# A graph layer in steps of 512 edges, with 64-row matmuls for the edge features

## The chip, the cores and the metric

One Trainium2 chip, of which the program uses one core. TensorE, VectorE, ScalarE, GpSimd and the DMA queues run side by side and wait for one another by semaphores. The metric is the device time of one execution in microseconds; the result is a median over several executions.

## The reference, cut to what matters

A message-passing layer on 6250 nodes of 256 features and 106250 edges of 64 features, sorted by target node, with a residual and two layer norms. All is float32.

```python
ei = concat([x[src], edge_attr], -1)                 # 106250 x 320
core = maximum(ei @ W1 + b1, 0) @ W2 + b2            # 106250 x 256
gate = sigmoid(ei @ Wg + bg)
agg = segment_sum(gate * core, dst, 6250)
out = layernorm(agg + x) * gamma + beta
return layernorm(x + out)
```

## The kernel before, in words

The node part of both linear layers is worked out once: a first stage makes `node_table`, 6250 rows of 512 numbers (`x @ W1 + b1` and `x @ Wg + bg`), with TensorE. Then the edge loop, which is nearly all of the time, runs over 832 tiles of 128 edges, taken as 416 pairs of two tiles, and four pairs are a group (8 tiles, 1024 edges). A last stage adds the residual and does the two norms.

Float32 products are made of two parts: a number is split into a rounded part (`_hi`) and the rest (`_lo`), and products of parts are added up in PSUM. That is why ScalarE copies (`h_hi`, `m_hi`) and VectorE subtracts (`h_lo`, `m_lo`).

What a pair of tiles goes through, and on which engine:

- GpSimd issues one indirect DMA per tile (L782), which gathers the 128 rows of `node_table` into a slot of `gat`, a ring of 16 slots. It waits until the slot's last reader is done. Per group it issues an addition of a window's sums into `node_sum` (L795).
- TensorE transposes the gathered hidden part into PSUM (`transpose_gathered`, L499, for two pairs at a time), adds the edge features' part to it (`front`, L512), adds the edge features' part to the gate (L519), multiplies by W2 (`core`, L532, 12 matmuls), and sums the messages per node with a 0/1 matrix `sel` (`segment`, L547). Its order is written out: transposes, `front` of pair k, `core` of pair k-1, `segment` of pair k-3.
- ScalarE copies the gathered gate part into PSUM (`seed_gate`, L367) and the bias b2 (`seed_core`, L370), and makes `h_hi` (L394), `m_hi` (L374), `gate` (L404) and, per group, `win_sum` (L382).
- VectorE makes `h_lo` (L663), `sel` (L669), `msg` (L638), `m_lo` (L642) and splits the edge features (L650, L654).

Edge features have 64 rows only, half of TensorE's 128. `ea_st` stacks `_hi` on partitions 0 to 63 and `_lo` on 64 to 127, and the weights `we_hi` and `we_lo` stand twice, on both halves, so that two full-height matmuls give all four products of the parts.

In PSUM, `ps_h`, `ps_g` and `ps_c` (hidden units, gate, core) have two banks each, one per pair in turn (`p = j % 2`):

```python
ps_h = [bank[i][:, :].rearrange("p (c e) -> p c e", c=2) for i in (0, 1)]
...
for c in range(2):
    for w in (we_hi, we_lo):
        mm = nc.tensor.matmul(ps_h[p][:, c, :], w[:, c * P:(c + 1) * P], ea, start=False, ...)
```

## Time and profile before

| what | value |
|---|---|
| median of 3 runs | 1564.63 us (1564.02 to 1566.09) |
| the profiled execution | 1566.01 us, its span 1564.2 us |
| mean granted clock of TensorE in the span | 0.959 |
| TensorE busy | 1422.5 us, 91% of the span |
| VectorE, ScalarE, GpSimd busy | 1311.8, 1191.4, 1140.2 us |
| edge loop, first gather to last window addition | 106.6 to 1466.1 us |

Busy is the time in which an engine has an instruction at work. Matmuls overlap, so a busy TensorE may still have room, and the distance from one matmul's start to the next one's tells more. A granted clock of 1.00 is 2.4 GHz. GpSimd's instructions here only issue DMAs; their transfers run on.

### The profile page before, as it was taken

The numbers are of one execution on the slowest core, as the hardware profiler recorded it, in microseconds if no ns is written. First come the engines' busy times: TensorE is split into PE (matmuls) and PEld (weight loads), VectorE is DVE, ScalarE is ACT, GpSimd is POOL, SyncE is SP. The second block draws the span as 40 slices with busy tenths as digits, with TensorE's granted clock in tenths as the row PEclk, the third lists the DMA queues.
The fourth block names the chain that finished last, engine by engine and source line by source line (L and its number), as shares of the span: only waits on it lengthen the run. The fifth ranks groups of instructions, "written<-read, shape, count | busy, mean of one in ns | idle before, by whom it ended". The sixth has DMA issues, their size and how long they took to land.

```text
span 1564.2 us, 39580 instructions
## 1 busy us (share of the span) xinstructions
PE 1422.5 (91%) x11948; PEld 1404.8 (90%) x11948; DVE 1311.8 (84%) x2847; ACT 1191.4 (76%) x2330; POOL 1140.2 (73%) x980
## 2 busy tenths in 40 slices
PE   4969999999999999999999999999999999999300
PEld 3749999999999999999999999999999999999300
DVE  2538888888888888888888888888888888888697
ACT  1118888888888888888888888888888888888466
POOL 1437777777777777777777777777777777777464
PEclk9979999999999999999999999999999999999655
DMA  6977777777777777777777777777777777777563
GB/s 228 334 238 200 196 193 188 192 194 191 194 193 193 194 193 192 193 194 194 193 193 194 194 192 194 194 193 194 194 193 192 194 193 192 192 192 192 178 202 119
DMA packets 117599, 307.61 MB, mean 197 GB/s; under 512 B 20518, under 2 KB 36347, under 8 KB 117453
## 3 DMA queue, kind: packets, MB, share of 16 engines
q0 software_dynamic: 81536, 231.80, 56.7%
q1 hardware_dynamic: 35741, 75.22, 14.5%
q10 hardware_dynamic: 288, 0.26, 0.1%
q14 instruction: 28, 0.23, 0.1%
q8 instruction: 6, 0.10, 0.0%
HBM read 274.21 MB, written 39.39 MB: 200 GB/s over the span
## 4 chain that ended last, share of the span: by engine, by line
PE 89%; DVE 6%; DMA 2%; SPq 2%; ACT 1%; issue 0%; POOL 0%; ACTq 0%; POOLq 0%; DVEq 0%
PE bank L532 38%; PE bank L512 14%; PE bank L519 13%; PE bank L547 13%; PE bank L499 8%; PE bank L483 3%; DVE n_bn L718 2%; DVE n_nm L746 2%; DMA node_table<-n_sum 1%; DVE n_sum L756 1%; SPq L254 0%; DVE n_mv L728 0%; ACT n_sum L448 0%; DMA gat<-node_table,src_idx 0%; SPq L261 0%
## 5 line engine op out<-in xcount | busy, mean ns | idle before, releaser
L782 POOL DMA_INDIRECT gat<-node_table,src_idx x832 | 887.1, 1066 | 273.5 <-issue 252.6
L532 PE MATMUL bank<-w_hi,h_lo 128*128 128x256 f32 x1664 | 471.7, 283 | 0.0
L532 PE MATMUL bank<-w_lo,h_hi 128*128 128x256 f32 x1664 | 471.6, 283 | 0.0
L532 PE MATMUL bank<-w_hi,h_hi 128*128 128x256 f32 x1664 | 471.6, 283 | 0.0
L394 ACT ACTIVATE h_hi<-bank 128x512 fp32r<-128x512 f32 x416 | 248.5, 597 | 227.2 <-PE bank L512 227.2
L663 DVE SCALAR_TENSOR_TENSOR h_lo<-bank,h_hi 128x512 fp32r<-128x512 f32 x416 | 287.9, 692 | 155.4 <-ACT h_hi L394 149.1
L532 PEld LDWEIGHTS bank<-w_hi,h_lo 128*128 128x128 f32 x1664 | 320.1, 192 | 0.0
L532 PEld LDWEIGHTS bank<-w_lo,h_hi 128*128 128x128 f32 x1664 | 319.8, 192 | 0.0
L532 PEld LDWEIGHTS bank<-w_hi,h_hi 128*128 128x128 f32 x1664 | 319.7, 192 | 0.0
L642 DVE TENSOR_TENSOR m_lo<-msg,m_hi 128x512 fp32r<-128x512 f32 x416 | 281.7, 677 | 1.4 <-ACT m_hi L374 1.4
L638 DVE TENSOR_TENSOR msg<-bank,gate 128x512 f32<-128x512 f32 x416 | 281.3, 676 | 1.5 <-PE bank L532 1.5
L374 ACT ACTIVATE m_hi<-msg 128x512 fp32r<-128x512 f32 x416 | 259.3, 623 | 2.2 <-DVE msg L638 2.2
L367 ACT ACTIVATE bank<-gat 128x512 f32<-128x512 f32 x416 | 251.1, 604 | 0.0
L370 ACT ACTIVATE bank<-b_b 128x512 f32<-128x512 f32 x416 | 250.7, 603 | 0.0
L404 ACT ACTIVATE gate<-bank 128x512 f32<-128x512 f32 x416 | 245.3, 590 | 0.3 <-PE bank L519 0.3
L512 PE MATMUL bank<-ea_st,we_hi 128*128 128x256 f32 x832 | 231.7, 301 | 0.0
L547 PE MATMUL bank<-m_hi,sel 128*128 128x256 f32 x832 | 217.7, 283 | 1.4 <-DVE m_lo L642 1.3
L519 PE MATMUL bank<-we_hi,ea_st 128*128 128x256 f32 x832 | 218.0, 284 | 0.7 <-ACT bank L367 0.7
L547 PE MATMUL bank<-m_lo,sel 128*128 128x256 f32 x832 | 218.0, 284 | 0.0
L519 PE MATMUL bank<-we_lo,ea_st 128*128 128x256 f32 x832 | 217.6, 283 | 0.0
L512 PE MATMUL bank<-ea_st,we_lo 128*128 128x256 f32 x832 | 216.7, 282 | 0.0
L795 POOL DMA_INDIRECT node_sum<-win_sum,sum_idx x104 | 169.3, 1628 | 47.7 <-ACT bank L367 26.5
(66 smaller groups left out, 2271.4 us busy)
## 6 DMA issues: line engine op xcount, KB each, us to landing
ea_raw<-in_eaT SPq DMA_DIRECT2D x208, 128.0 KB
gat<-node_table,src_idx POOLq DMA_INDIRECT x832, 3.8
node_table<-n_sum SPq DMA_DIRECT2D x48, 256.0 KB, 6.9
n_x<-in_x SPq DMA_DIRECT2D x16, 384.0 KB, 3.7
n_sum<-node_sum SPq DMA_DIRECT2D x16, 384.0 KB, 3.9
out<-n_sum SPq DMA_DIRECT2D x16, 384.0 KB, 2.4
x_raw<-in_xT SPq DMA_DIRECT2D x6, 896.0 KB, 10.2
node_sum<-in_x SPq DMA_DIRECT2D x6, 896.0 KB
```

Of the source, the lines that this page charges most:

```text
L367: nc.scalar.activation(ps_g[j % 2], gat[:, t:t + 2, H:], ACT.Copy).then_inc(g_seeded, 1)
L370: nc.scalar.activation(ps_c[j % 2], b2_b[:], ACT.Copy).then_inc(c_seeded, 1)
L374: nc.scalar.activation(m_hi[:, p], msg[:, p], ACT.Copy).then_inc(mhi_done, 1)
L394: nc.scalar.activation(h_hi[:, p], ps_h[p], ACT.Relu).then_inc(hhi_done, 1)
L512: mm = nc.tensor.matmul(ps_h[p][:, c, :], w[:, c * P:(c + 1) * P], ea, start=False, stop=(c == 1 and w is we_lo), skip_group_check=True)
L519: mm = nc.tensor.matmul(ps_g[p][:, t, :], ea[:, t * P:(t + 1) * P], w[:, H:], start=False, stop=(w is we_lo), skip_group_check=True)
L532: mm = nc.tensor.matmul(ps_c[p][:, t, :], a[:, p, c, t * P:(t + 1) * P], b[:, c, :], start=False, stop=(t == 1 and i == len(terms) - 1), s ...
L547: mm = nc.tensor.matmul(ps_sum, sel[:, j, t, :], m[:, p, t, :], start=(j == 0 and t == 0 and m is m_hi), stop=(j == PPG - 1 and t == 1 and ...
L638: nc.vector.tensor_tensor(msg[:, p], ps_c[p], gate[:, p], ALU.mult).then_inc(msg_done, 1)
L642: nc.vector.tensor_tensor(m_lo[:, p], msg[:, p], m_hi[:, p].bitcast(F32), ALU.subtract).then_inc(mlo_done, 1)
L663: nc.vector.scalar_tensor_tensor(out=h_lo[:, p], in0=ps_h[p], scalar=0.0, in1=h_hi[:, p].bitcast(F32), op0=ALU.max, op1=ALU.subtract).then ...
L782: nc.gpsimd.indirect_dma_start(gat[:, slot, :], None, node_table, bass.IndirectOffsetOnAxis(ap=src_idx[:, col:col + 1], axis=0)).then_inc( ...
```

## The change

The step of the edge loop becomes a quad, four tiles (512 edges); there are 208. A quad's hidden units, gate and core lie in two banks each, with no second buffer (`ps_hb`, `ps_gb`, `ps_cb`); ScalarE and VectorE work on 1024 columns per instruction. `msg`, `m_hi` and `m_lo` have one buffer too. Groups for the window sums are of three quads (12 tiles, 70 groups instead of 104), with `win_sum` twice. The ring of gathered rows has 24 slots, with one semaphore per quad.

The edge features of a quad's first two tiles lie on partitions 0 to 63, those of the other two on 64 to 127. `_hi` and `_lo` are tensors of their own (`ea_hi`, `ea_lo`), each split once at 128 rows. `front` runs three products of parts (the product of the two `_lo` parts is left out), each as two matmuls of 64 rows, one per half, into different banks.

TensorE's order is: transposes of quad q, `segment` of q-3, `front` of q, `core` of q-1.

```diff
-TPG = 8
-PPG = TPG // 2
-GROUPS = -(-E // (TPG * P))
-TILES = GROUPS * TPG
-PAIRS = GROUPS * PPG
-GE = TPG * P
-HALF = GE // 2
+TPQ = 4
+QPG = 3
+QE = TPQ * P
+TPG = TPQ * QPG
+WE = TPG * P
+GE = QE
+QUADS = GROUPS = -(-E // QE)
+TILES = QUADS * TPQ
+WINS = -(-QUADS // QPG)
+RING = 2 * QPG
+BLOCKS = QUADS // RING
+TAIL = QUADS - BLOCKS * RING
+USES = [-(-(QUADS - s) // RING) for s in range(RING)]
...
-        bank = [ctx.enter_context(nc.psum_tensor(f"bank{i}", [P, 512], F32)) for i in range(8)]
-        ps_h = [bank[i][:, :].rearrange("p (c e) -> p c e", c=2) for i in (0, 1)]
-        ps_g = [bank[i][:, :].rearrange("p (t f) -> p t f", t=2) for i in (2, 3)]
-        ps_c = [bank[i][:, :].rearrange("p (t f) -> p t f", t=2) for i in (4, 5)]
-        ps_sum = bank[6][:, 0:H]
-        ps_misc = bank[7]
+        def ps(name, banks):
+            return ctx.enter_context(nc.psum_tensor(name, [P, banks, 512], F32))
+        ps_hb, ps_gb, ps_cb = ps("ps_hb", 2), ps("ps_gb", 2), ps("ps_cb", 2)
+        ps_sb, ps_mb = ps("ps_sb", 1), ps("ps_mb", 1)
+        ps_h = ps_hb[:].rearrange("p a (c e) -> p a c e", c=2)
+        ps_g = ps_gb[:].rearrange("p a (t f) -> p (a t) f", t=2)
+        ps_c = ps_cb[:].rearrange("p a (t f) -> p (a t) f", t=2)
+        ps_sum = ps_sb[:, 0, 0:H]
+        ps_misc = ps_mb[:, 0, :]
...
-        ea_raw = sb("ea_raw", [DE, 2, HALF])
-        ea_st = sb("ea_st", [P, PPG, 2 * P], F32R)
-        h_hi = sb("h_hi", [P, 2, 2, 2 * P], F32R)
-        h_lo = sb("h_lo", [P, 2, 2, 2 * P], F32R)
-        gate = sb("gate", [P, 2, 2, H])
-        msg = sb("msg", [P, 2, 2, H])
-        m_hi = sb("m_hi", [P, 2, 2, H], F32R)
-        m_lo = sb("m_lo", [P, 2, 2, H], F32R)
-        sel = sb("sel", [P, PPG, 2, WIN], F32R)
-        win_sum = sb("win_sum", [P, H])
+        ea_raw = sb("ea_raw", [P, 2, QPG, 2 * P])
+        ea_hi = sb("ea_hi", [P, 2, 2 * P], F32R)
+        ea_lo = sb("ea_lo", [P, 2, 2 * P], F32R)
+        h_hi = sb("h_hi", [P, 2, 2, 2, 2 * P], F32R)
+        h_lo = sb("h_lo", [P, 2, 2, 2, 2 * P], F32R)
+        gate = sb("gate", [P, 2, TPQ, H])
+        msg = sb("msg", [P, TPQ, H])
+        m_hi = sb("m_hi", [P, TPQ, H], F32R)
+        m_lo = sb("m_lo", [P, TPQ, H], F32R)
+        sel = sb("sel", [P, 2, TPQ, WIN], F32R)
+        win_sum = sb("win_sum", [P, 2, H])
...
-        gat = sb("gat", [P, SLOTS, 2 * H])
+            grp_i = early.enter_context(nc.sbuf_tensor("grp_i", [WINS, WE], I32))
+        gat = sb("gat", [P, RING, TPQ, 2 * H])
...
+                def load_ea(g, h, n=QPG):
+                    for a in range(2):
+                        sp.dma_start(ea_raw[a * DE:(a + 1) * DE, h, 0:n],
+                                     eaT[bass.ds(g * QPG, n), :, a * 2 * P:(a + 1) * 2 * P].rearrange(
+                                         "q d e -> d q e")).then_inc(ea_loaded[h], 16)
+                def load_next(g, h, n=QPG):
+                    sp.wait_ge(ea_lo_done, ps * QUADS + (g - 1) * QPG)
+                    load_ea(g, h, n)
...
+            def seed_gate(ps, b, i):
+                q = ps * QUADS + (b * RING + i)
+                b, i = (b, i) if i < RING else (b + 1, 0)
+                act.wait_ge(gathered[i], (ps * USES[i] + b) * 64 + 64)
+                nc.scalar.activation(ps_g, gat[:, i, :, H:], ACT.Copy).then_inc(g_seeded, 1)
+            def seed_core(q, first=False):
+                if not first:
+                    act.wait_ge(msg_done, q)
+                nc.scalar.activation(ps_c, b2_b[:], ACT.Copy).then_inc(c_seeded, 1)
...
+            def act_cycle(ps, b, i, n=2 * RING, last=False):
+                q = ps * QUADS + (b * RING + i)
+                if n >= 1:
+                    seed_core(q - 1, first=n == 1)
+                act.wait_ge(h_ready, q + 1)
+                if n >= 2:
+                    act.wait_ge(core_ready, q - 1)
+                nc.scalar.activation(h_hi[:, i % 2], ps_h, ACT.Relu).then_inc(hhi_done, 1)
+                if n >= RING - 1 and i % QPG == QPG - 1:
+                    copy_sum(q - QPG, ps * WINS + (b * 2 + i // QPG - 1), (i // QPG + 1) % 2, first=n < RING + QPG)
+                if n >= 2:
+                    msg_high(q - 2, first=n == 2)
+                act.wait_ge(g_ready, q + 1)
+                if n >= 2:
+                    act.wait_ge(msg_done, q - 1)
+                nc.scalar.activation(gate[:, i % 2], ps_g, ACT.Sigmoid).then_inc(gate_done, 1)
+                if not last:
+                    act.wait_ge(gate_done, q + 1)
+                    seed_gate(ps, b, i + 1)
...
-            def front(k, gc, j):
-                p = j % 2
-                pe.wait_ge(ea_lo_done, k + 1)
-                ea = ea_st[:, j, :]
...
+            TERMS = ((ea_hi, we_hi), (ea_hi, we_lo), (ea_lo, we_hi))
+            def front(q, p):
+                pe.wait_ge(ea_lo_done, q + 1)
                 for c in range(2):
-                    for w in (we_hi, we_lo):
-                        mm = nc.tensor.matmul(ps_h[p][:, c, :], w[:, c * P:(c + 1) * P], ea, start=False,
-                                              stop=(c == 1 and w is we_lo), skip_group_check=True)
+                    for n, (ea, w) in enumerate(TERMS):
+                        for half in range(2):
+                            rows = slice(half * DE, half * DE + DE)
+                            mm = nc.tensor.matmul(ps_h[:, half, c, :], w[rows, c * P:(c + 1) * P], ea[rows, p, :],
+                                                  start=False, stop=(c == 1 and n == 2), skip_group_check=True)
                 mm.then_inc(h_ready, 1)
-                pe.wait_ge(g_seeded, k + 1)
+                pe.wait_ge(g_seeded, q + 1)
                 for t in range(2):
-                    for w in (we_hi, we_lo):
-                        mm = nc.tensor.matmul(ps_g[p][:, t, :], ea[:, t * P:(t + 1) * P], w[:, H:],
-                                              start=False, stop=(w is we_lo), skip_group_check=True)
+                    for n, (ea, w) in enumerate(TERMS):
+                        for half in range(2):
+                            rows = slice(half * DE, half * DE + DE)
+                            mm = nc.tensor.matmul(ps_g[:, half * 2 + t, :], ea[rows, p, t * P:(t + 1) * P], w[rows, H:],
+                                                  start=False, stop=(n == 2), skip_group_check=True)
                 mm.then_inc(g_ready, 1)
...
-            def pe_group(ps, half, odd, first=False):
-                gc = ps * GROUPS + (half * 2 + odd)
-                for j in range(PPG):
-                    k = gc * PPG + j
-                    if first and j < 2:
-                        transpose_gathered(ps, half, odd, k, (j,), first)
-                    elif j % 2 == 0:
-                        transpose_gathered(ps, half, odd, k, (j, j + 1), first)
-                    front(k, gc, j)
-                    if not first or j >= 1:
-                        core(k - 1, (j - 1) % PPG)
-                    if not first or j >= 3:
-                        segment(k - 3, gc if j >= 3 else gc - 1, (j - 3) % PPG, first)
...
+            def pe_cycle(ps, b, i, n=RING):
+                q = ps * QUADS + (b * RING + i)
+                transpose_gathered(ps, b, i, q, first=n == 0)
+                if n >= 3:
+                    segment(q - 3, (i + 1) % 2, ps * WINS + (b * 2 + (i // QPG - 1)), i % QPG, first=n == 3)
+                front(q, i % 2)
+                if n >= 1:
+                    core(q - 1, (i + 1) % 2)
...
-            def dve_group(ps, g, first=False, last=False):
-                gc = ps * GROUPS + g
-                for j in range(PPG):
-                    k, p = gc * PPG + j, j % 2
-                    dve.wait_ge(hhi_done, k + 1)
-                    nc.vector.scalar_tensor_tensor(out=h_lo[:, p], in0=ps_h[p], scalar=0.0, in1=h_hi[:, p].bitcast(F32),
-                                                   op0=ALU.max, op1=ALU.subtract).then_inc(hlo_done, 1)
-                    if not first:
-                        dve.wait_ge(seg_done, k - 3)
-                    rel = dst_rel[:, bass.ds(g * TPG + 2 * j, 2)]
-                    nc.vector.tensor_tensor(sel[:, j], iota_row[:, None, :].to_broadcast([P, 2, WIN]),
-                                            rel[:, :, None].to_broadcast([P, 2, WIN]), ALU.is_equal).then_inc(sel_ready, 1)
-                    ahead = (gc + (j + 2) // PPG, (j + 2) % PPG) if j < 2 or not last else None
-                    if ahead:
-                        ea_high(*ahead)
-                    if not first or j >= 2:
-                        msg_low(k - 2, p)
-                    if not first or j >= 1:
-                        message(k - 1, (j - 1) % 2)
-                    if ahead:
-                        ea_low(*ahead)
...
+            def dve_cycle(ps, b, i, n=RING, last=False):
+                o = b * RING + i
+                q, p = ps * QUADS + o, i % 2
+                if n >= 2:
+                    message(q - 2, p, first=n == 2)
+                if not last:
+                    h, j = (i + 1) // QPG % 2, (i + 1) % QPG
+                    g = ps * (WINS // 2) + (b if i + 1 < RING else b + 1)
+                    ea_high(q + 1, 1 - p, g, h, j, first=n == 0)
+                if n >= 2:
+                    select(q - 2, p, dst_rel[:, bass.ds(o * TPQ - 2 * TPQ, TPQ)], first=n <= 3)
+                if not last:
+                    ea_low(q + 1, 1 - p, h, j)
+                hidden_low(q, p)
+                if n >= 2:
+                    msg_low(q - 2)
...
+            def gather(ps, o):
+                i, use = o % RING, o // RING
+                if use > 0:
+                    pool.wait_ge(h_ready, ps * QUADS + (o - RING + 1))
+                    pool.wait_ge(g_seeded, ps * QUADS + (o - RING + 1))
+                    pool.wait_ge(gathered[i], ps * (64 * USES[i]) + 64 * use)
                     waited()
-                for t in range(2 * j, 2 * j + 2):
-                    col, slot = g * TPG + t, odd * TPG + t
+                for t in range(TPQ):
+                    col = o * TPQ + t
                     nc.gpsimd.indirect_dma_start(
-                        gat[:, slot, :], None, node_table,
-                        bass.IndirectOffsetOnAxis(ap=src_idx[:, col:col + 1], axis=0)).then_inc(gathered[slot], 16)
+                        gat[:, i, t, :], None, node_table,
+                        bass.IndirectOffsetOnAxis(ap=src_idx[:, col:col + 1], axis=0)).then_inc(gathered[i], 16)
...
+                for o in range(QUADS):
+                    gather(ps, o)
+                    if o >= RING + 5 and (o - RING - 5) % QPG == 0:
+                        add_sum(ps, (o - RING - 5) // QPG)
```

On TensorE, in the loop, this is `front` of one pair before the change (in the names, `ea_st` are the stacked features, `bank` any PSUM bank; L512 hidden units, L519 gate; L532 is the first row of `core`):

```order
L512 MATMUL bank<-ea_st,we_hi 128x256 [waits ea_lo_done]
L512 MATMUL bank<-ea_st,we_lo 128x256
L512 MATMUL bank<-ea_st,we_hi 128x256
L512 MATMUL bank<-ea_st,we_lo 128x256
L519 MATMUL bank<-we_hi,ea_st 128x256 [waits g_seeded]
L519 MATMUL bank<-we_lo,ea_st 128x256
L519 MATMUL bank<-we_hi,ea_st 128x256
L519 MATMUL bank<-we_lo,ea_st 128x256
L532 MATMUL bank<-w_hi,h_hi 128x256 [waits hlo_done,c_seeded]
```

and this is the part of `front` of one quad in the changed kernel that makes the hidden units, and the beginning of its gate (`x2` are the two halves):

```order
L537 MATMUL ps_hb<-ea_hi,we_hi 128x256 [waits ea_lo_done]
L537 MATMUL ps_hb<-ea_hi,we_hi 128x256
L537 MATMUL ps_hb<-ea_hi,we_lo 128x256 x2
L537 MATMUL ps_hb<-ea_lo,we_hi 128x256 x2
L537 MATMUL ps_hb<-ea_hi,we_hi 128x256 x2
L537 MATMUL ps_hb<-ea_hi,we_lo 128x256 x2
L537 MATMUL ps_hb<-ea_lo,we_hi 128x256 x2
L546 MATMUL ps_gb<-we_hi,ea_hi 128x256 [waits g_seeded]
L546 MATMUL ps_gb<-we_hi,ea_hi 128x256
L546 MATMUL ps_gb<-we_lo,ea_hi 128x256 x2
```

Eight full-height matmuls per pair, 16 for four tiles, have become 24 of 64 rows, which stand in twos; behind them come 24 rows of `core` instead of 12.

On VectorE, this is a pair's cycle in the loop before the change (`h_lo` of the pair, `m_lo` of two pairs earlier, `msg` of the one before):

```order
L663 SCALAR_TENSOR_TENSOR h_lo<-bank,h_hi 128x512 [waits hhi_done]
L667 REGISTER_ALU
L669 ISA [waits seg_done]
L669 TENSOR_TENSOR sel<-iota_row,dst_rel 128x256
L649 ISA
L650 CAST ea_st<-ea_raw 64x256 [waits ea_loaded1]
L641 REGISTER_ALU
L642 TENSOR_TENSOR m_lo<-msg,m_hi 128x512 [waits mhi_done]
L638 TENSOR_TENSOR msg<-bank,gate 128x512 [waits gate_done,core_ready]
L653 REGISTER_ALU
L654 TENSOR_TENSOR ea_st<-ea_raw,ea_st 64x256 [waits ea_hi_done]
```

and this a quad's cycle in the changed kernel (`msg`, `sel` and `m_lo` of two quads earlier, the features of the next quad, `h_lo` of this one):

```order
L662 REGISTER_ALU [waits gate_done,core_ready]
L663 TENSOR_TENSOR msg<-ps_cb,gate 128x1024 [waits mlo_done]
L676 CAST ea_hi<-ea_raw 128x256 [waits g_ready]
L686 REGISTER_ALU
L687 ISA [waits seg_done]
L687 TENSOR_TENSOR sel<-iota_row,dst_rel 128x512
L679 REGISTER_ALU
L680 TENSOR_TENSOR ea_lo<-ea_raw,ea_hi 128x256 [waits ea_hi_done]
L692 REGISTER_ALU
L693 SCALAR_TENSOR_TENSOR h_lo<-ps_hb,h_hi 128x1024 [waits hhi_done]
L667 TENSOR_TENSOR m_lo<-msg,m_hi 128x1024 [waits mhi_done]
```

`msg` has moved to the front of the cycle and `h_lo` near its end, `m_lo` comes last and waits for `m_hi` of the same quad; and `msg` now waits for the `m_lo` before it, since it has one buffer.

## Rows read from the trace of the kernel before

**Rows 1.** the page's busy shares, and TensorE's loop by stretches (start:end, length, busy us and instructions of each engine, granted clock, DMA share, GB/s).

```profile
PE 1422.5 (91%) x11948; PEld 1404.8 (90%) x11948; DVE 1311.8 (84%) x2847; ACT 1191.4 (76%) x2330; POOL 1140.2 (73%) x980
...
800.00:1000.00 200.00, 200.00 (x1738) 200.00 (x1737) 175.99 (x373) 166.05 (x326) 157.64 (x140) 1.00 0.73 192
```

**Rows 2.** the chain of waits near the loop's end: start us, us, what.

```profile
1443.38 0.64 PE bank L499 x8
1444.01 0.54 PE bank L512 x4
1444.55 0.48 PE bank L519 x4
1445.03 1.44 PE bank L532 x12
1446.47 0.48 PE bank L547 x4
...
1449.83 0.63 PE bank L499 x8
```

**Rows 3.** groups by line, of core's matmuls: busy us, mean ns | idle before.

```profile
L532 PE MATMUL bank<-w_hi,h_lo 128*128 128x256 f32 x1664 | 471.7, 283 | 0.0
```

**Rows 4.** groups by line and form, VectorE and ScalarE.

```profile
L663 DVE SCALAR_TENSOR_TENSOR h_lo<-bank,h_hi 128x512 fp32r<-128x512 f32 x416 | 287.9, 692 | 155.4 <-ACT h_hi L394 149.1
...
L654 DVE TENSOR_TENSOR ea_st<-ea_raw,ea_st 64x256 fp32r<-64x256 f32 x416 | 174.5, 419 | 13.0
...
L650 DVE CAST ea_st<-ea_raw 64x256 fp32r<-64x256 f32 x416 | 116.1, 279 | 6.6 <-DMA ea_raw<-in_eaT 6.5
...
L382 ACT ACTIVATE win_sum<-bank 128x256 f32<-128x256 f32 x104 | 39.9, 383 | 1.7 <-PE bank L547 1.7
...
L591 DVE TENSOR_TENSOR wtab_lo<-wtab_raw,wtab_hi 128x1024 fp32r<-128x1024 f32 x1 | 1.2, 1225 | 8.9 <-ACT wtab_hi L347 8.9
...
L347 ACT ACTIVATE wtab_hi<-wtab_raw 128x1024 fp32r<-128x1024 f32 x1 | 1.1, 1056 | 6.1 <-DMA wtab_raw<-in_wg 6.1
```

**Rows 5.** GpSimd's timeline: start us, us, engine, line, work [idle before].

```profile
113.14 0.95 POOL L782 DMA_INDIRECT gat<-node_table,src_idx  x1 [0.30 <-issue]
114.40 0.95 POOL L782 DMA_INDIRECT gat<-node_table,src_idx  x1 [0.30 <-issue]
...
707.73 1.63 POOL L795 DMA_INDIRECT node_sum<-win_sum,sum_idx  x1 [0.30 <-ACT bank L367]
...
713.82 1.34 POOL L782 DMA_INDIRECT gat<-node_table,src_idx  x1 [0.30 <-issue]
...
720.64 1.63 POOL L795 DMA_INDIRECT node_sum<-win_sum,sum_idx  x1 [0.30 <-ACT bank L367]
722.58 0.98 POOL L782 DMA_INDIRECT gat<-node_table,src_idx  x1 [0.31 <-issue]
```

**Rows 6.** VectorE's timeline in the same stretch.

```profile
713.66 0.68 DVE L642 TENSOR_TENSOR m_lo<-msg,m_hi 128x512 fp32r<-128x512 f32 x1
714.27 0.68 DVE L638 TENSOR_TENSOR msg<-bank,gate 128x512 f32<-128x512 f32 x1
```

**Rows 7.** the chain of waits at the end of the edge loop.

```profile
1453.40 0.49 PE bank L512 x4
1453.92 0.60 ACT h_hi L394
...
1462.29 3.81 DMA node_sum<-win_sum,sum_idx
```

**Rows 8.** timelines of GpSimd and ScalarE at the start of the edge loop.

```profile
110.62 0.95 POOL L782 DMA_INDIRECT gat<-node_table,src_idx  x1 [0.30 <-issue]
...
117.34 0.59 ACT L394 ACTIVATE h_hi<-bank 128x512 fp32r<-128x512 f32 x1
```

**Rows 9.** the page's DMA issues: out<-in, queue, count, us to landing.

```profile
gat<-node_table,src_idx POOLq DMA_INDIRECT x832, 3.8
```

326 lines of the change are left out of this document (150 added, 176 removed).

## The prediction

> **What bounds the kernel now.** I read the page's busy shares first: TensorE is busy 91% of the span, and in the stretch from 800 to 1000 us it is busy all 200 us of 200 at a granted clock of 1.00, its 2.4 GHz level, while VectorE, ScalarE and GpSimd have 176, 166 and 158 us [rows 1]. So in the edge loop TensorE is the bound, unless it only looks busy. The chain of waits says that it isn't padding: from one block of eight transposes to the next it walks TensorE alone, 0.64 us transposes, 0.54 and 0.48 for the edge features into the hidden units and the gate, 1.44 for `core`, 0.48 for `segment`, then the same without transposes (0.48, 0.48, 1.44, 0.48), 6.46 us together; from start to start it is 6.45 [rows 2]. That is two pairs, 512 edges, what the changed kernel calls a quad. 208 of them are 1342 us, and from the second `h_hi` (first quad's features done, 117.34) to the last (1453.92) the trace has 1336.6 us for 207 [rows 7, 8], 6.457 each. Only what changes these 6.45 us, or the ends of the loop, changes the time.
>
> Two more prices come from the same chain: a 256-column matmul with its weight load costs 0.12 us (twelve in 1.44), a 128-column one 0.08 (eight in 0.64), though a single one is recorded as 283 ns long [rows 2, 3].
>
> **TensorE after the change.** Per quad it keeps 8 transposes (0.64), 8 segment matmuls (0.96) and 24 core matmuls (2.88): 4.48 us. The 16 full-height feature matmuls (1.98 with the 0.06 lost behind the transposes) become 24 of half height, in 12 twins, one on each partition half, into different banks. No row of before shows a half-height matmul, so I bound a twin. Below: its halves run together, 0.12 us as one matmul of that length, 12 x 0.12 = 1.44. Above: they run one after the other, 24 x 0.12 = 2.88. Between: if each load and issue takes what the transposes show, 0.08, 24 x 0.08 = 1.92. I take 1.44: the halves share no partition and no bank, and two such loads would have to fit in 0.12 us, 0.06 each against the 0.08 that a load and a 128-column stream take in turn. This is the step that I trust least.
>
> Twice a quad TensorE passes between full and half height. Below this costs nothing; the nearest row is the first matmul behind the transposes, 0.06 us late (0.54 against 0.48) [rows 2]; above, the next one starts only when the last has ended, 0.283 - 0.12 = 0.16 [rows 2, 3]. I take 0.11, the middle, so 0.22 per quad. In the Trainium skill, "TensorEngine Tiling (Array Packing)", section Tiling Modes, a change of the tiling mode drains the engine, while tiles within a mode run loads and matmuls in parallel; no run here shows either. By its drain at the upper price the quad would be 4.48 + 1.44 + 0.32 = 6.24 us and the time about 1524.
>
> So a quad is 4.48 + 1.44 + 0.22 = 6.14 us: 0.31 less than 6.45.
>
> **Whether the others keep up with 6.14.** VectorE and ScalarE work on 1024 columns per instruction instead of twice 512, and hidden, gate and core each have one PSUM buffer of two banks where two of one bank alternated. That makes a ring through both: `message` frees `ps_c`, `seed_core` refills it, then on ScalarE `h_hi`, on VectorE `hidden_low`, `msg_low`, and the next `message`. Prices at 1024 columns: VectorE 1.23 (row of `wtab_lo`), ScalarE 1.06 (row of `wtab_hi`) [rows 4]; a following instruction starts some 0.08 before the recorded end (the message of 714.27 follows `m_lo` of 713.66 by 0.61, recorded 0.68) [rows 6]. Ring: 1.23 + 0.97 + 1.06 + 1.15 + 1.15 = 5.56, with three handovers of 0.03 (the last relu, 1453.92, starts 0.03 behind its matmuls) [rows 7] 5.65 us. Where a window is copied (0.38 [rows 4], every third quad) it is about 0.13 more. Hidden under 6.14 with 0.4 to spare; had TensorE less to do than 5.65, this would be the time. In busy time, VectorE has four wide instructions, of which the select is half as wide: 3 x 1.23 + 0.69 + 0.42 + 0.28 = 5.1 us, ScalarE 5 x 1.06 + 0.13 = 5.4 [rows 4].
>
> The waits of TensorE: `core` of one quad needs the seed behind the message of the quad before: 0.16 + 1.23 + 0.03 + 1.06 = 2.5 us after that core, in which TensorE has transposes, segment and features, 0.64 + 0.96 + 1.44 + 0.22 = 3.26. Cover 0.8. The next transposes need `hidden_low`: 1.06 + 1.23 + 0.1 = 2.4 us behind the hidden features, under gate features and core, 0.72 + 2.88 = 3.6. Cover 1.2. Without that cover each would cost what is missing, once a quad.
>
> GpSimd: free of others it issues a gather each 1.26 us (113.14 to 114.40) and needs 1.94 for a window addition (720.64 to 722.58) [rows 5]. Before: 8 gathers and one addition, 12.0 us, for two quads; the trace has 12.91 between two additions (707.73, 720.64), since some of the eight are stretched, as that of 713.82 from 0.95 to 1.34. After: 12 x 1.26 + 1.94 = 17.06 for three quads, 5.69 each; 34 additions fewer help here only. The stretched gather lies over the `m_lo` of 713.66, which has both operands in SBUF [rows 6]: 0.9 us are lost per four `m_lo` of 0.68, a third of their length. Three of 1.23 would cost 1.2 in three quads: 6.09 each, just under 6.14.
>
> DMA moves the same bytes (edge features in pieces of 1 KB instead of 2, two issues of SP per three quads instead of per two, loaded a group ahead) but in 6.14 instead of 6.45: busy share 0.73 [rows 1] becomes 0.77. The ring of 24 slots gives a gather more room than 16 did, and landing takes 3.8 us [rows 9].
>
> **The ends.** Start: the first transposes need four gathers instead of two, the fourth issued by 110.62 + 0.95 and landed 3.8 later, 115.4 [rows 8, 9]; transposes and hidden features 1.36 and 0.16 to their end: 117, as the second `h_hi` before (117.34). End: before, 12.3 us from the last `h_hi` (1453.92) to the landing of the last addition (1462.29 + 3.81) [rows 7]; after 1.06 + 1.23 + 3.04 core + 1.23 + 1.06 + 1.23 + 1.12 segment + 0.38 copy + 0.7 + 3.8 and gaps of 0.5: 15.4. I add 3. One pass stays one: 106250 edges on 6250 nodes are 17 each, 1536 edges of a group span about 90 nodes, and a second pass needs 128.
>
> **Sum.** 207 x (6.14 - 6.45) = -64, +3: 61 us less than the profiled 1566.0, 1505; that execution was 1.4 above the median of the runs, so 1504 us.
>
> **Rivals.** (1) *Loads set the pace of the twins.* 0.08 per load, features 1.92: 4.48 + 1.92 + 0.22 = 6.62 a quad, +35 +3, 1603 us; 1557 if the passages cost nothing, 1624 if 0.16 each. It turns to slower once features and passages together exceed 1.95 us. For it: 128-column loads never came faster than 0.08 in a row. Against: in that row each load and stream waits its turn behind the one before; what two loads on different partitions cost, no row shows.
> (2) *The halves run in turn.* 2.88 + 4.48 + 0.22 = 7.58, +234 +3, about 1800 us; nothing in the trace excludes it.
> (3) *GpSimd becomes the bound.* If each longer `m_lo` blocks a gather for half its length, 0.6, three quads take 17.06 + 1.8, 6.29 each: -33 +3, 1535 us. For it: the stretched gather [rows 5], and 6.09 lies so close to my 6.14. Against: in before the lost time is a third, not half. In the Trainium skill, "SBUF — State Buffer", section "SBUF: two separate sides", VectorE with two SBUF inputs and GpSimd exclude each other on a shared port for the whole instruction; the trace agrees for some gathers (1.34 against 0.95) [rows 5]; no row here shows that the whole instruction is waited for, 0.39 is less than the 0.68 of `m_lo`.
>
> **How the numbers follow.** Forecast 0.52, with its own range 1458 (passages free: 5.92 a quad, -110 +3) to 1526 (6.24 and a stall of 0.02). Loads 0.20, in turn 0.15, GpSimd 0.13. About 0.2% is what a measurement can tell here. Faster: 0.52 + 0.13 and 0.02 of the loads' case, 0.67; within 0.2% 0.03 and slower 0.15, both of the loads' case; with (2) slower is 0.30. The range leaves out (2) and the upper quarter of (1): 1458 to 1605.
>
> **What would show it.** Right: the first twin's two matmuls start within a few ns, the next twin 0.12 later; feature blocks of 0.72; some 0.1 between segment and features and before core; transposes 6.1 apart; TensorE still 100% busy in the loop; additions 70. Wrong: starts 0.08 or 0.12 apart within a twin (1, 2); transposes waiting on gathers (3); core waiting on `seed_core`, which would mean that the ring or the single buffers bind and I mispriced a 1024-column instruction.

## The result and the profile after

The changed kernel takes 1540.61 us (median of 4 runs, 1539.77 to 1541.66) against 1565.14 us (4 runs, 1564.02 to 1566.09): a ratio of 0.9844 with an interval of 0.9827 to 0.9861. That is 24.5 us less; the forecast was 61 less. The direction was right and the time lies in the range, but well over half of the expected gain is missing. The profiled execution took 1540.61 us, 25.4 less than that of before, so its rows can be set beside those of before one by one. Ratios and their intervals leave out single executions over 1.5% longer than the fastest of the same kernel; of the runs below only e9 had any.

The stretch of the edge loop that [rows 1] showed, now of the changed kernel (start:end, length, busy us and instructions of PE, PEld, DVE, ACT, POOL, then granted clock, DMA share, GB/s):

```profile
800.00:1000.00 200.00, 200.00 (x2027) 191.56 (x2024) 150.65 (x189) 159.79 (x171) 158.25 (x138) 1.00 0.74 195
```

TensorE is still busy all 200 us at a granted clock of 1.00, and every other engine less than before or as much. The bound hasn't moved. But PEld, which was at 200 of 200, is at 191.56: in some 4% of the time no weights are being loaded. That is the first sign of the passages.

The chain of waits, where [rows 2] stood (start us, us, what):

```profile
800.96 3.06 PE ps_cb L557 x24
804.01 0.64 PE ps_hb L522 x8
804.65 1.01 PE ps_sb L571 x8
805.66 0.91 PE ps_hb L537 x12
806.58 0.71 PE ps_gb L546 x12
...
810.34 0.64 PE ps_hb L522 x8
```

Again TensorE alone, 0.64 + 1.01 + 0.91 + 0.71 + 3.06 = 6.33 us a quad; from the transposes of 804.01 to those of 810.34 it is 6.33 too. The forecast was 6.14, before was 6.45. Two blocks have twelve half-height matmuls each, and the one that follows another of half height takes 0.71 where the first takes 0.91. `core` takes 3.06 for the 24 matmuls that cost 2.88 before, and `segment` 1.01 instead of 0.96.

TensorE's timeline shows what the first block of each kind pays (start us, us, engine, line, work; x2 are two matmuls that start together):

```profile
805.39 0.28 PE L571 MATMUL ps_sb<-m_lo,sel 128*128 128x256 f32 x1
805.60 0.39 PE L537 MATMUL ps_hb<-ea_hi,we_hi 64*128 64x256 f32 x2
805.82 0.28 PE L537 MATMUL ps_hb<-ea_hi,we_lo 64*128 64x256 f32 x2
```

and the weight loads of the same stretch:

```profile
805.27 0.19 PEld L571 LDWEIGHTS ps_sb<-m_lo,sel 128*128 128x128 f32 x1
805.59 0.18 PEld L537 LDWEIGHTS ps_hb<-ea_hi,we_hi 64*128 64x128 f32 x2
805.70 0.19 PEld L537 LDWEIGHTS ps_hb<-ea_hi,we_lo 64*128 64x128 f32 x2
```

The two halves of a twin start together (x2); the twins behind the first follow 0.12 apart, as full-height matmuls do, since a block of six that follows another one takes 0.71. At each change of height two distances are long instead of one: 0.21 to the first matmul of the new height (805.39 to 805.60) and 0.22 from it to the second, and the first is recorded 0.39 long instead of 0.28. Together that is about 0.19 more than two distances of 0.12; the way back to full height has the same (807.01, 807.22, 807.44). The loads show where it arises. Within one height a load starts 0.12 ahead of its matmul, while the matmul before is at work (805.27 for 805.39, 805.70 for 805.82). The first load of the new height starts with its matmul instead (805.59 for 805.60), 0.32 behind the load before. Two such gaps of 0.13 between loads (0.32 - 0.19) in each of 31.6 steps make 8.2 of the 8.4 us in which PEld had nothing to do.

The other engines. A group by line (busy us, mean ns | idle before, with what ended it), of the changed kernel:

```profile
L693 DVE SCALAR_TENSOR_TENSOR h_lo<-ps_hb,h_hi 128x1024 fp32r<-128x1024 f32 x208 | 254.8, 1225 | 250.0 <-ACT h_hi L422 250.0
```

One of its rows of waits between 300 and 1400 us (us in total, times, longest):

```profile
DVE h_lo L693 <- ACT h_hi L422: 200.2, 174, 1.2
```

VectorE's instructions of 1024 columns cost the 1225 ns that [rows 4] gave, ScalarE's 1022 to 1058 where it gave 1056. At its longest wait VectorE stands 1.15 us a quad (200.2 / 174), ScalarE at its own, for `msg` ahead of the seed of `ps_cb`, 0.99 (172.9 / 174). TensorE has no wait in this stretch.

At the loop's ends, the timelines of SP's queue and of ScalarE up to the first `h_hi`, for [rows 8]; the chain that follows answers to [rows 7], with the last `h_hi` at 1420.31:

```profile
8.52 0.81 SPq L264 DMA_DIRECT2D grp_i<-in_dst  x1
...
111.65 1.02 ACT L422 ACTIVATE h_hi<-ps_hb 128x1024 fp32r<-128x1024 f32 x1 [1.87 <-PE ps_hb L537]
```

And the chain behind the last `h_hi` (start us, us, what):

```profile
1420.97 3.06 PE ps_cb L557 x24
...
1424.06 1.24 DVE msg L663
...
1425.32 1.04 ACT ps_cb L396
...
1426.39 3.12 PE ps_cb L557 x24
...
1436.51 3.83 DMA node_sum<-win_sum,sum_idx
```

The first quad's `h_hi` is 5.7 us earlier than the corresponding one of before (117.34). From the last `h_hi` to the landing of the last addition (1436.51 + 3.83 = 1440.34) it takes 20.0 us, where before took 12.2.

So the 25.4 us are: 207 steps from 6.457 to 6.322 (1308.66 us from 111.65 to 1420.31), -27.9; start -5.7; end +7.8; and 0.4 behind the loop. The forecast had -64, 0 and +3.

### The profile page after: what moved, and what is told of

The parts are those of the page before. It is cut to its first block, busy times and chain, and to the rows that moved or that the text cites. A ratio compares the mean times of both kernels' runs of the same rounds, so it can differ in the third digit from the quotient of the medians.

```text
span 1538.3 us, 37139 instructions
## 1 busy us (share of the span) xinstructions
PE 1396.2 (91%) x13612; PEld 1322.9 (86%) x13612; DVE 1124.7 (73%) x1600; ACT 1124.5 (73%) x1256; POOL 1120.2 (73%) x946
## 4 chain that ended last, share of the span: by engine, by line
PE 90%; DVE 6%; DMA 2%; ACT 1%; issue 0%; POOL 0%; SPq 0%; ACTq 0%; POOLq 0%; DVEq 0%
PE ps_cb L557 41%; PE ps_sb L571 14%; PE ps_hb L537 12%; PE ps_gb L546 10%; PE ps_hb L522 9%; PE ps_hb L509 4%; DVE n_bn L755 2%; DVE n_nm L783 2%; DVE n_sum L793 1%; DMA x_raw<-in_xT 1%; DMA node_sum<-win_sum,sum_idx 0%; DMA node_table<-n_sum 0%; DVE n_mv L765 0%; ACT n_sum L474 0%; DMA gat<-node_table,src_idx 0%
## 5 line engine op out<-in xcount | busy, mean ns | idle before, releaser
L557 PE MATMUL ps_cb<-w_hi,h_hi 128*128 128x256 f32 x1664 | 491.3, 295 | 1.5 <-ACT ps_cb L396 1.3
L557 PE MATMUL ps_cb<-w_hi,h_lo 128*128 128x256 f32 x1664 | 469.4, 282 | 0.0
L557 PE MATMUL ps_cb<-w_lo,h_hi 128*128 128x256 f32 x1664 | 469.1, 282 | 0.0
L693 DVE SCALAR_TENSOR_TENSOR h_lo<-ps_hb,h_hi 128x1024 fp32r<-128x1024 f32 x208 | 254.8, 1225 | 250.0 <-ACT h_hi L422 250.0
L557 PEld LDWEIGHTS ps_cb<-w_hi,h_hi 128*128 128x128 f32 x1664 | 313.4, 188 | 29.7 <-ACT ps_cb L396 1.9
L663 DVE TENSOR_TENSOR msg<-ps_cb,gate 128x1024 f32<-128x1024 f32 x208 | 254.7, 1225 | 85.3 <-PE ps_cb L557 85.1
L557 PEld LDWEIGHTS ps_cb<-w_lo,h_hi 128*128 128x128 f32 x1664 | 313.5, 188 | 0.0
L557 PEld LDWEIGHTS ps_cb<-w_hi,h_lo 128*128 128x128 f32 x1664 | 313.4, 188 | 0.0
L667 DVE TENSOR_TENSOR m_lo<-msg,m_hi 128x1024 fp32r<-128x1024 f32 x208 | 253.7, 1220 | 2.1 <-ACT m_hi L403 2.1
L571 PE MATMUL ps_sb<-m_hi,sel 128*128 128x256 f32 x832 | 221.7, 299 | 2.9 <-DVE m_lo L667 2.9
L403 ACT ACTIVATE m_hi<-msg 128x1024 fp32r<-128x1024 f32 x208 | 220.2, 1058 | 0.0
L432 ACT ACTIVATE gate<-ps_gb 128x1024 f32<-128x1024 f32 x208 | 212.6, 1022 | 0.0
```

Source lines behind the costliest of these rows:

```text
L403: nc.scalar.activation(m_hi[:], msg[:], ACT.Copy).then_inc(mhi_done, 1)
L432: nc.scalar.activation(gate[:, i % 2], ps_g, ACT.Sigmoid).then_inc(gate_done, 1)
L557: mm = nc.tensor.matmul(ps_c[:, t, :], a[:, p, t // 2, c, (t % 2) * P:(t % 2 + 1) * P], b[:, c, :], start=False, stop=(t % 2 == 1 and n == ...
L571: mm = nc.tensor.matmul(ps_sum, sel[:, p, t, :], m[:, t, :], start=(j == 0 and t == 0 and m is m_hi), stop=((j == QPG - 1 or last) and t = ...
L663: nc.vector.tensor_tensor(msg[:], ps_c, gate[:, p], ALU.mult).then_inc(msg_done, 1)
L667: nc.vector.tensor_tensor(m_lo[:], msg[:], m_hi[:].bitcast(F32), ALU.subtract).then_inc(mlo_done, 1)
```

## The experiments

Theory P: a step is the sum of TensorE's own work plus what each passage between heights costs, and everything else is hidden. Rivals: the half-height matmuls are paced by something else (their loads, half by half), or another engine sets the step.

**e1, features at full height.** The other parts of the change are kept. The stacked features of before (`_hi` over `_lo`, two products of full height) in the quad's loop, ring and groups:

```diff
-for n, (ea, w) in enumerate(TERMS):
-    for half in range(2):
-        rows = slice(half * DE, half * DE + DE)
-        nc.tensor.matmul(ps_h[:, half, c, :], w[rows, c * P:(c + 1) * P], ea[rows, p, :], ...)
+for w in (we_hi, we_lo):
+    nc.tensor.matmul(ps_h[:, half, c, :], w[:, c * P:(c + 1) * P], ea_st[:, p, half * 2 * P:(half + 1) * 2 * P], ...)
```

> The changed kernel with the edge features at full height again (upper and lower halves hold the rounded part and the rest, 16 matmuls of 128 rows per quad, all four products); steps, groups and ring stay. Theory P (each passage between half- and full-height matmuls costs TensorE 0.18 to 0.19 us, twins run together): the quad has no passage, 0.64 + 1.01 + 1.92 + 2.88 = 6.45 us against 6.33, so about 25 us slower than the changed kernel, 1563 to 1571 us. Rival W (the losses belong to the first matmul behind a wait or of a block, not to the height): they stay, 6.45 + 0.37 = 6.82, about 1640 us. Rival S (the steps of four tiles or the single buffers cost the time): blocks of TensorE show gaps that half height does not explain, above 1575 us.

Measured: 1555.89 us, ratio 0.994 (0.9923 to 0.9956), below every theory's figure. Its chain:

```profile
800.21 2.86 PE ps_cb L552 x24
803.06 0.64 PE ps_hb L521 x8
803.70 1.02 PE ps_sb L566 x8
804.72 0.94 PE ps_hb L533 x8
805.66 0.94 PE ps_gb L541 x8
```

6.40 us a step, and no long distance anywhere but 0.06 behind the transposes. `core` is back at 2.86, so the 0.20 more in the changed kernel's `core` is the passage (0.18 against the 2.88 of before). The features cost 1.88 here; in the changed kernel 1.43 for twelve twins and two passages of 0.19 and 0.18 to 0.20, 1.80 to 1.82. Half height as such gives 0.45 a step and pays 0.37 to 0.39 back; 0.07 remain (6.40 - 6.33). Against before the step is 0.05 to 0.06 shorter, in blocks that read 0.94 and 2.86 where twice 0.48 and twice 1.44 stood [rows 2]; no row says why. Over 207 steps that is some -11 us, and with the changed kernel's start (-6) and end (+8) the -9 that were measured.

**e2, two more passages.** The segment matmuls go between the two blocks of features, so that a step changes height four times:

```diff
+front(q, i % 2)
 if n >= 3:
     segment(q - 3, ...)
-front(q, i % 2)
+front_gate(q, i % 2)
```

> The changed kernel with the segment matmuls moved between the hidden and the gate features, so that TensorE passes four times a quad instead of twice; no work is added. Theory P: two more passages of 0.18 to 0.19 us each, less the 0.05 behind the transposes, 0.32 to 0.38 us a quad, 66 to 79 us slower than the changed kernel: 1605 to 1620 us. Rival W: the same number of waits and blocks, within 10 us of 1541. Rival S: as now, or better by what an earlier h_hi gives.

Measured: 1612.06 us, ratio 1.0295 (1.0278 to 1.0312), as theory P says. Its chain:

```profile
807.02 0.90 PE ps_hb L537 x12
807.91 1.14 PE ps_sb L573 x8
809.05 0.92 PE ps_gb L548 x12
809.97 3.08 PE ps_cb L559 x24
```

Each block now carries a passage: 0.90 and 0.92 instead of 0.71, segment 1.14 instead of 0.96, core 3.08 instead of 2.88, so 0.18 to 0.21 each. The 71.5 us more than the changed kernel are 0.345 a step, for two passages more and the loss behind the transposes, which is gone: the passage takes it in. This is the direct price of the disputed term.

**e3, one half after the other.** The loop over the halves is outermost, the number and size of matmuls is unchanged:

```diff
-for c in range(2):
-    for n, (ea, w) in enumerate(TERMS):
-        for half in range(2):
+for half in range(2):
+    for c in range(2):
+        for n, (ea, w) in enumerate(TERMS):
```

> The changed kernel with the loop over the halves outermost: six matmuls on the lower 64 rows, then six on the upper, instead of alternating; the same 24 matmuls, the same two passages. If halves run together only when neighbours in the order lie on different halves (theory P): 24 x 0.12 = 2.88 instead of 1.44, save one overlapping twin at each turn: 1.1 to 1.44 us a quad more, 1770 to 1840 us. If half-height matmuls are cheaper by themselves or are reordered: no change, 1541 us.

Measured: 1613.08 us, ratio 1.0303 (1.0285 to 1.032): neither figure. TensorE's timeline of this kernel:

```profile
803.48 0.38 PE L537 MATMUL ps_hb<-ea_hi,we_hi 64*128 64x256 f32 x1
...
803.83 0.39 PE L537 MATMUL ps_hb<-ea_hi,we_hi 64*128 64x256 f32 x2
```

Three matmuls of the lower half run alone, the third from 803.82, then the upper half's first starts beside the fourth (x2, 0.39 long, as a first one of a height) and both halves run side by side, three matmuls apart. In the program the upper half's first stands behind all six of the lower half. So the halves overlap even where the program has them one after the other, with an offset of 0.35 us, and the offset is what is lost: 0.35 a step x 207 = 72 us, measured 72.5. Twins in turn in the program are worth that 0.35.

**e5, segment first.** The segment matmuls go ahead of the transposes, so that the loss behind the transposes meets the passage:

```diff
-transpose_gathered(ps, b, i, q, first=n == 0)
 if n >= 3:
     segment(q - 3, ...)
+transpose_gathered(ps, b, i, q, first=n == 0)
 front(q, i % 2)
```

> The changed kernel with the segment matmuls ahead of the transposes, so that the passage to half height stands behind the transposes. If the 0.05 us lost behind the transposes is a loss of the same kind as the passage and merges with it: 0.05 a quad, 10 us less than 1541, 1528 to 1534 us. If losses add: 1541. If the segment matmuls, now 0.64 us earlier in the cycle, wait for m_lo (which ends 0.14 before the transposes start now): up to 0.1 us a quad slower, to 1560.

Measured: 1552.45 us, ratio 0.9911 (0.9894 to 0.9927), 12 us slower than the changed kernel. Its chain:

```profile
810.12 1.10 PE ps_sb L571 x8
...
811.86 0.90 PE ps_hb L537 x12
```

The hidden features behind the transposes cost 0.90, no more than behind the segment: the merge is there. But segment takes 1.10 instead of 0.96. The message's rest (`m_lo`) is the last thing that VectorE does in a step, behind `h_lo`, and segment now asks for it 0.64 us earlier; here `m_lo` ends at 809.88 and the first segment matmul starts at 810.02, 0.18 behind the last of `core`. That this is the wait is tested next.

**e6, segment first, with the message's rest early.** The same, and on ScalarE `m_hi` ahead of `h_hi`, on VectorE `m_lo` ahead of `h_lo`:

```diff
 # ScalarE
 seed_core(q - 1)
+msg_high(q - 2)
 ... h_hi ...
-msg_high(q - 2)
 # VectorE
+msg_low(q - 2)
 hidden_low(q, p)
-msg_low(q - 2)
```

> The segment matmuls stand ahead of the transposes, as in e5, and in each step ScalarE writes the rounded message (m_hi) ahead of the rounded hidden layer, VectorE the message's rest (m_lo) ahead of the hidden layer's. Theory P (a step is the sum of TensorE's work and two passages; what e5 lost was the wait for m_lo): the segment matmuls wait for nothing, a step takes 0.96 + 0.64 + 0.91 + 0.71 + 3.06 = 6.28 us or a little less, 0.05 below the 6.325 of the changed kernel, over 207 steps 10 us: 1527 to 1533 us. Rival R (the hidden layer's rounding, now 1.05 us later, becomes late for the core or for ScalarE's next round): the wait moves to h_lo or to seed_gate and a step stays at 6.33 us or more: 1539 us or more.

Measured: 1525.81 us (1524.79 to 1527.13), ratio 0.9752 (0.9739 to 0.9765), a little better than theory P's band, and faster than both kernels. Its chain:

```profile
801.65 0.96 PE ps_sb L571 x8
802.61 0.65 PE ps_hb L522 x8
803.26 0.92 PE ps_hb L537 x12
804.17 0.71 PE ps_gb L546 x12
804.88 3.05 PE ps_cb L557 x24
```

Together 6.29, and over 80 steps, between the transposes at 302.35 and those at 802.61 in the chain, 500.26 / 80 = 6.253. The segment matmuls stand at 0.96 and wait for nothing, so what e5 lost was the wait for `m_lo`; the 0.05 behind the transposes is inside the passage. 0.07 a step x 207 = 14 us, measured 14.8.

**e7, a third of the twins less.** Leaves out one of the three products of the edge features (rest of the features by the rounded weights), so the output lacks that part:

```diff
-TERMS = ((ea_hi, we_hi), (ea_hi, we_lo), (ea_lo, we_hi))
+TERMS = ((ea_hi, we_hi), (ea_hi, we_lo))
```

> Leaves out one of the three products of the edge features (the rest of the features by the rounded weights), so that a step has 8 twins instead of 12; every transfer and every operation of the other engines stays. Theory P (TensorE's own work is the whole step of 6.325 us, every other engine and the transfers are hidden): a step takes 6.325 - 4 x 0.118 = 5.85 us, over 207 steps 98 us less than the changed kernel: 1440 to 1448 us. Rival G (GpSimd, whose four gathers and a third of an addition were 5.69 us free and 6.09 us with their stretching, or the loop through message, seed and core, 5.65 us, is next): a step takes 6.1 us or more and TensorE waits: 1490 us or more. In between, the loop of VectorE and ScalarE shows waits but the gain is over half of P's.

Measured: 1483.93 us, ratio 0.9478 (0.9463 to 0.9492), so a step of 6.05; from the transposes at 300.9 to those at 1269.9 us it is 969.0 / 160 = 6.056. TensorE's own work would be 5.85. This kernel's chain of waits between 800 and 820 us, its shares by line:

```profile
by line: POOL gat L817 66.0%; issue 26.5%; POOL node_sum L830 8.3%; POOLq L804 0.6%; POOLq L810 0.5%; POOLq L813 0.4%; POOLq L827 0.2%; POOLq L811 0.1%
```

And GpSimd's timeline in that stretch:

```profile
804.59 0.95 POOL L817 DMA_INDIRECT gat<-node_table,src_idx  x1 [0.30 <-issue]
805.84 1.67 POOL L830 DMA_INDIRECT node_sum<-win_sum,sum_idx  x1 [0.30 <-issue]
```

The chain has left TensorE and is GpSimd's, which issues one gather behind the other with only its 0.30 between, and between 300 and 1270 us TensorE waits 51 times for a gather, up to 1.0 us. GpSimd's floor in this kernel is therefore 6.05 us a step, between rival G's 5.69 and 6.09. The ring through VectorE and ScalarE (5.65 worked out) isn't reached: `h_lo` still waits 1.2 us a step for ScalarE.

That floor can't be carried over to the other kernels as it stands. In the changed kernel GpSimd needs 18.99 us for three quads from one addition to the next (807.33 to 826.32), 1.93 more than the free 17.06, so 6.33 a quad, and between 300 and 1400 us none of its gathers waits for a slot. In e6, whose step is shorter, it stands once in three quads for TensorE, 1.5 us. GpSimd's and VectorE's timelines of the changed kernel show what the loss goes by:

```profile
815.14 1.22 DVE L667 TENSOR_TENSOR m_lo<-msg,m_hi 128x1024 fp32r<-128x1024 f32 x1
815.21 1.97 POOL L817 DMA_INDIRECT gat<-node_table,src_idx  x1 [0.30 <-issue]
...
821.24 0.95 POOL L817 DMA_INDIRECT gat<-node_table,src_idx  x1 [0.30 <-issue]
821.47 1.21 DVE L667 TENSOR_TENSOR m_lo<-msg,m_hi 128x1024 fp32r<-128x1024 f32 x1
```

A gather that starts 0.07 us behind `m_lo` takes 1.02 longer than 0.95, nearly all that is left of `m_lo` (1.15). One that starts 0.23 ahead of it takes 0.95. The prediction's "a third of their length" was an average over four `m_lo` of the kernel before. So by how much GpSimd is covered at a given step isn't shown; shown is that TensorE doesn't wait for it in the changed kernel or in e6, and does in e7.

**b0, e8 and e10, the start.** The first `h_hi` is 5.7 us early, which no part of the forecast has. Three runs of the kernel before look for the reason. First it runs again, unchanged:

> The kernel before once more, unchanged, for a second profile of its start. Theory I (the start's 5.7 us come of the change: the first profile shows the issue of the last window's indices taking 7.34 us on SP's queue, where the changed kernel's takes 0.81): this issue takes over 5 us again and the first gather starts at about 106.6 us. Rival N (a difference from one execution to the next): the issue takes about 1 us and the first gather starts at about 100.8 us, as in the changed kernel.

Then the last group's 778 indices in two pieces of one transfer, and then the 103 full rows as 96 and 7:

```diff
-sp.dma_start(grp_i[GROUPS - 1:GROUPS, 0:rest], dst[(GROUPS - 1) * GE:E][None, :])
+sp.dma_start(grp_i[GROUPS - 1:GROUPS, 0:rest].rearrange("o (r e) -> o r e", r=2),
+             dst[(GROUPS - 1) * GE:E].rearrange("(o r e) -> o r e", o=1, r=2))
```

> The kernel before with one edit at its start: the 778 indices of the last group are loaded as two pieces of 389 in one transfer, where one row of 778 was loaded. Theory I (the shape of this transfer made SP's queue stand for 7.4 us, and the gain of the start comes from the changed kernel's load of another shape, not from its steps): the issue takes about 1 us, the first gather starts at about 101 us and the time falls by 5 to 7 us: 1558 to 1560 us. Rival Q (the queue was full and the issue stood for the transfers ahead of it): the next issue stands as long, the first gather stays at 106 to 108 us, and the time at 1563 to 1567 us.

```diff
-sp.dma_start(grp_i[0:GROUPS - 1, :], dst[0:(GROUPS - 1) * GE]...)
+for lo, hi in ((0, 96), (96, GROUPS - 1)):
+    sp.dma_start(grp_i[lo:hi, :], dst[lo * GE:hi * GE]...)
```

> The kernel before with one edit at its start: the 103 full rows of the groups' indices (4 KB each) are loaded as 96 rows and 7 rows in two transfers, where one transfer took 103. In the profile of before the queue stands 7.3 us on the transfer behind it while the DMA engines move about 22 GB/s, 4 KB in each 0.19 us, as if one engine worked off a run of rows. Theory I2 (103 rows are spread unevenly, where the changed kernel's 69 rows of 6 KB are not): the stand is gone, the first gather starts at 100 to 102 us and the time is 1558 to 1560 us. Rival Q2 (the spread has nothing to do with it): the stand stays within 2 us of 7.3, the first gather starts at 106 to 108 us, and the time is 1564 to 1566 us.

The timeline of SP's queue at the transfer behind the groups' rows, in b0 (its first gather starts at 107.72):

```profile
8.51 7.36 SPq L254 DMA_DIRECT2D grp_i<-in_dst  x1
```

And in e10, with GpSimd's timeline at the first gather:

```profile
8.71 0.22 SPq L255 DMA_DIRECT2D grp_i<-in_dst  x1
...
99.72 1.15 POOL L783 DMA_INDIRECT gat<-node_table,src_idx  x1 [20.12 <-DMA node_table<-n_sum]
```

In b0 the queue stands 7.36 us again, so it isn't a matter of one execution. In e8, in two pieces, it stands 7.51 and the time is the same, 1565.47 us (ratio 1.0001, 0.9992 to 1.001), as rival Q had it: the shape of the small transfer isn't the reason, and theory I falls in that form. In e10, with 96 and 7 rows, it stands 0.22, the first gather is 8 us earlier, and the time is 1558.73 us (ratio 0.9964, 0.9951 to 0.9978), 5.9 us less. So one transfer of 103 rows of 4 KB holds up what is queued behind it; the changed kernel has 69 rows of 6 KB, because its groups are larger, and its queue doesn't stand. The 5.9 us are to be had without the rest of the change, and they are about the 5.7 of the changed kernel's start; that its start gains by this load alone is argued from the two numbers, as no run gives the changed kernel a load of 103 rows. While the queue stands, in b0, the DMA engines' mean busy share falls away (tenths, 40 slices of 0.19 us from 8.5 to 16 us):

```profile
DMA  8999999989999999999997654434333210010000
```

From some 4 us after the start of the stand fewer and fewer engines are at work, at its end about one of 16 now and then, and still the queue doesn't go on: something is worked off by few engines. In the Trainium skill, "DMA: Bandwidth & Descriptors", section "Why a DMA increments its semaphore by 16 and not by 1", a transfer is spread over the largest number of engines, up to 16, that divides its outer dimension, so that 127 partitions go to one engine. By that rule 103 rows would be on 1 engine, 69 on 3, 96 on 16 and 7 on 7; the trace agrees, 7.36 us of stand for the first and 0.81 and 0.22 for the others, though no row names the engine.

**e9, full height in the better order.** The features of e1 in the order of e6, which takes no further edit:

> The features at full height with two products (as in e1) in the order of e6. Theory P: no passage, and nothing lost behind the transposes or by a wait: a step takes 0.96 + 0.64 + 1.88 + 2.87 = 6.35 us, against 6.25 us in e6 and 6.40 us in e1: 1543 to 1548 us. It then lies 0.10 us a step above e6, which is what half height gives once its two passages are paid. Rival R (e6 gained by its order alone and the passages cost nothing more than the product would): a step of 6.25 us or less, 1528 us or less.

Measured: 1557.47 us, the median of seven executions (five of 1556.43 to 1558.13 us, two of 1586.05 and 1600.64), ratio 0.9946 (0.9933 to 0.996): a step of 6.40, no better than e1 (1555.89) and some 10 us above the band of theory P. Rival R, at 1528 or less, falls clearly: the early rest doesn't gain by its order alone. But theory P's 6.35 isn't met either. In the profiled execution TensorE is busy all 200 us between 300 and 500 us, and its chain there is:

```profile
305.93 0.95 PE ps_sb L566 x8
306.88 0.63 PE ps_hb L521 x8
307.51 1.02 PE ps_hb L533 x8
308.54 0.94 PE ps_gb L541 x8
309.48 2.85 PE ps_cb L552 x24
```

Together 6.39, and 307.62 / 48 = 6.41 over the 48 steps between the transposes of 197.77 and 505.39. So the 0.05 sits behind the transposes again: `segment` stands in front of them at 0.95, and the hidden features, now behind them, take 1.02 instead of the 0.94 of e1. Theory P was wrong to expect nothing lost there, for no passage follows that would take the loss in. In this order half height is worth about 0.15 us a step (6.40 - 6.253, and 31.7 us of the times over 207 steps), twice the 0.07 of the changed kernel. The kernel was run once more:

> The kernel of e9 once more, for a profile of an undisturbed execution: its timed runs of 1557 us, 0.05 us a step above what theory P gave, have no profile. Theory P, as far as it stands: the chain shows 0.64, 0.94, 0.94 and 2.86 us and a stretch of 1.0 us or more at the segment matmuls, where the 0.05 sits. Rival V (the step has a wait of another engine): the chain leaves TensorE, and gathers or VectorE stand in it.

This run took 1598.79 us. In it from 200 us on, and in the profiled execution before it from some 600 us on, the chain is GpSimd's gathers, TensorE waits for some of them, up to 1.2 us, and a step takes 6.6. That is rival V's sign, but not where the timed runs lose their 0.05, since the stretch above has 6.4 without a wait. Why GpSimd falls behind there stays open. A kernel with every matmul at half height, which would have no passage at all, wasn't tried.

## Why the prediction was wrong, step by step

- **TensorE is the bound and stays it**: right. The chain of the changed kernel is TensorE's alone.
- **Twins run together, 12 x 0.12 = 1.44**: right, 0.71 for six. This was the step trusted least. Rivals 1 (loads, 0.08 each) and 2 (halves in turn) fall with it; even when the program puts the halves in turn they overlap, and cost 0.35.
- **The passages, 0.11 each with bounds of 0 and 0.16**: this is the step that failed. They cost 0.19 and 0.18 here, and 0.18 to 0.21 with four of them, above the upper bound. The bound counted one distance only: the next matmul starts when the last has ended, 0.283 behind it instead of 0.12. The first matmul of the new height does better than that, 0.21, which is 0.09 over 0.12. But the second is another 0.22 behind it, and this second 0.10 wasn't in the sum. The rows of the loads show what the bound left out: the first load of the new height doesn't run ahead of its matmul. 0.37 - 0.22 = 0.15 a step, 31 us.
- **The 0.06 lost behind the transposes** was dropped: it was counted into the 1.98 of features that goes away. But it belongs to whatever follows transposes, which in the new order is the segment block (1.01 instead of 0.96). 0.05 a step, 10 us. With the changed order `segment` stands behind the transposes, and e6 shows the loss given back. In e9 the features stand behind the transposes with no passage between, and there the loss is on them (1.02). These two terms, less 0.01 on the twins, are the 0.19 between 6.14 and 6.33 in the chain's rounded rows, 39 us; counted over all 207 steps the loop gained 28 instead of 64, 36 us less.
- **The drain.** In the Trainium skill, "TensorEngine Tiling (Array Packing)", section Tiling Modes, a change of the tiling mode drains the engine; the trace agrees that a change costs, 0.18 to 0.21 us each, and that no load of the new height runs ahead into the old one, but the first matmul of the new height is recorded 0.07 ahead of the recorded end of the last (805.60 against 805.39 + 0.28). The estimate that the prediction gave by this rule was 6.24 and 1524 us, closer than the forecast but with too low a price.
- **VectorE's and ScalarE's ring of 5.65 under 6.14**: right in its prices (1225 and 1022 to 1058 ns) and in that nothing waits for it; both stand about 1 us a step. No run came down to 5.65, so that figure itself isn't shown.
- **TensorE's covers, 0.8 and 1.2**: right inside the loop, no wait shows. At the end of the loop the cover of `seed_core` is gone, and there it appears.
- **GpSimd, 5.69 free and 6.09 with stretching**: right in that TensorE doesn't wait for it; the price isn't a fixed one. In the run with fewer twins three steps of 6.056 are 18.17, 1.1 over the free 17.06, about a third of each `m_lo`. In the changed kernel it is 1.93, rather more than the half of rival 3 (1.8). Rival 3's price came true, but not what it said would follow: TensorE waits for no gather, and in e6 a shorter TensorE step shortened the time. Whether GpSimd would have kept up with 6.14 in the changed order isn't shown.
- **DMA share up to 0.77**: 0.74 at a step of 6.33; nothing waits for it.
- **The end, +3**: it is +7.8. `core` of the last quad was put right behind the last `h_lo`, 2.3 us after the last `h_hi`. In the chain the core of the quad before runs until 3.7 us after the last `h_hi`, then come its message (1.24) and the seed of `ps_c` (1.04), because one buffer serves both, and only then, at 1426.39, the last core. That is 3.8 us. Some 0.7 more are in the last segment matmuls, told below.
- **The start, 0**: it is -5.7, by e10's 5.9 from a load that the prediction passed over.

Sum of the misses, by the profiled executions: 36 on the loop and 5 on the end, less 6 at the start, 35; the forecast's -61 and the -25.4 that came differ by 35.6. One figure of the prediction is added up wrongly: 6.24 and a stall of 0.02 give 207 x (6.26 - 6.45) + 3 = -36, so 1528 and not 1526; nothing rests on it.

## What to carry to other kernels

Packing two 64-row matmuls side by side pays 0.12 us per pair, but each change of height costs about 0.19 us here, more than a matmul and a half: put all half-height work of a step into one run, and let the passage fall where something is lost anyway, as behind transposes: that doubled what half height gives, from 0.07 to about 0.15 us a step. Price a loss by the place in the order that causes it, not by the instructions that happen to bear it, for it stays when they go. And where a group's size changes, look at the loads that it reshapes, on SP's queue too.
